# First layer's edge pass: order of TensorE's work, and which PSUM buffers it shares

## The edit

The feature product waits for `keyed`, counted up when the key addition ends, and no longer for `multiplied`. `multiplied` is counted up by the multiplication itself and no longer by an instruction behind the second add. The query product gets two PSUM buffers, `p_e` moves into the second half of the bank of `p_l`, and TensorE's `emit` does the products of quad c + 1 first and the sums of quad c - 8 behind them.

```diff
-    PER = RQ0 * 7 + RQ0 // LQ0 * 5
+    PER = RQ0 * 5 + RQ0 // LQ0 * 5
...
-        p_q = pb("p_q", [P, QS, D])
+        p_q = [pb(f"p_q{u}", [P, QS, D]) for u in range(2)]
...
-        p_e = pb("p_e", [P, 512])
+        p_e = p_l[:, 256:512]
...
                     # VectorE, add(t)
-                        v.settle(but=1 if live(i, c) and t < 3 else 0)
+                        v.settle(but=1 if live(i, c) and t == 2 else 0)
...
                     # VectorE, emit(c)
-                        v.did(V.tensor_tensor(key, key, p_t[:, :, :], ALU.add))
+                        V.tensor_tensor(key, key, p_t[:, :, :], ALU.add).then_inc(keyed, 1)
                     add(0)
                     if live(i, c):
-                        v.settle(but=1 if live(i, a) else 0)
+                        dve.wait_ge(keyed, nth0(i, c + 1))
                         dve.wait_ge(queries, nth0(i, c + 1))
-                        v.did(V.tensor_tensor(key, key, p_q[:, :, :], ALU.mult))
+                        V.tensor_tensor(key, key, p_q[c % 2][:, :, :], ALU.mult).then_inc(multiplied, 1)
                     add(1)
                     if live(i, c):
-                        v.settle(but=1 if live(i, a) else 0)
-                        dve.sem_inc(multiplied, 1)
+                        dve.wait_ge(multiplied, nth0(i, c + 1))
...
                     # TensorE, edge(c)
-                        pe.wait_ge(multiplied, nth0(i, c))
+                        pe.wait_ge(keyed, nth0(i, c))
                     M(p_t[:, :, :].rearrange("p t d -> p (t d)"), feat[c % 4][:, :], wbd[:, :, :].rearrange("p t d -> p (t d)"),
                       start=True, stop=True).then_inc(times, 1)
                     pe.wait_ge(oht_built, nth0(i, c + 1))
+                    if i is not None or c >= 2:
+                        pe.wait_ge(multiplied, nth0(i, c - 1))
                     for t in range(QS):
-                        last = M(p_q[:, t, :], oht[c % 3][:, t * P:(t + 1) * P], qm[:, bass.ds(of[t], 1), 0:D], start=True, stop=True)
+                        last = M(p_q[c % 2][:, t, :], oht[c % 3][:, t * P:(t + 1) * P], qm[:, bass.ds(of[t], 1), 0:D], start=True, stop=True)
...
                 def emit(i, c):     # TensorE
                     w = c - LAG0 - 1
+                    if live(i, c + 1):
+                        edge(i, c + 1)
                     if live(i, w):
                         pe.wait_ge(scaled, nth0(i, w + 1))
...
                             last.then_inc(sums, 1)
-                    if live(i, c + 1):
-                        edge(i, c + 1)
                     if c % LQ0 == 0 and live(i, c - LQ0):
                         g = c - LQ0
                         pe.wait_ge(leveled, group(i, g, 1, 1))
+                        if i is not None or g >= LQ0:
+                            pe.wait_ge(spread, group(i, g))
```

More of the change, by code:

```diff
@@ L996, in edges0 @@
         oht_built, times, queries, points = sem("oht_built"), sem("times"), sem("queries"), sem("points")
-        multiplied, squared = sem("multiplied"), sem("squared")
+        keyed, multiplied, squared = sem("keyed"), sem("multiplied"), sem("squared")
         rooted, leveled, turned, maxed, exps = sem("rooted"), sem("leveled"), sem("turned"), sem("maxed"), sem("exps")
```

## The computation

```python
q_dst = Q[dst] + rel_q[edge_type].reshape(-1, H, DH)
k_src = K[src] + rel_k[edge_type].reshape(-1, H, DH)
v_src = V[src] + rel_v[edge_type].reshape(-1, H, DH)
k_src = k_src + (time_emb @ Wt + bt).reshape(-1, H, DH)      # the feature product
euclid = jnp.sum(q_dst * k_src, axis=-1) / np.float32(np.sqrt(DH))
...
euclid = euclid * decay
man_dist = jnp.linalg.norm(m[src] - m[dst], axis=-1)[:, None]
hyp = -hyp_beta[None, :] * man_dist * decay
logits = alpha * euclid + (1.0 - alpha) * hyp
seg_max = jax.ops.segment_max(logits, dst, num_segments=n)
ex = jnp.exp(logits - seg_max[dst])
denom = jax.ops.segment_sum(ex, dst, num_segments=n)
attn = ex / denom[dst]
agg = jax.ops.segment_sum(v_src * attn[..., None], dst, num_segments=n).reshape(n, D)
```

## Baseline

| what | value |
|---|---|
| median of 3 runs | 3489.39 us |
| profiled execution | 3508.95 us, its span 3507.1 us |
| busy over the whole span: PE, DVE, ACT, POOL | 72%, 72%, 33%, 53% |
| busy in 900 to 1100 us (200 us): PE, DVE, ACT, POOL | 171.14, 175.68, 102.54, 147.05 us |
| granted clock, DMA share there | 1.00, 0.67 |
| the adds (L1134), 700 to 1500 us | 585 of 294 ns; 15.8 us idle before them, ended by DVE L1183, DVE L1188 and issue |
| ACT idle before the evictions (L1242), 700 to 1500 us | 160.4 us, of which 149.0 us ended by the sums (L1308) |
| PE idle before the feature product (L1284), 700 to 1500 us | 116.3 us, ended by VectorE's semaphore instruction of L1154 |

### Profiler output for the unedited kernel

How to read it: one execution, slowest core, us unless ns; L and a number is a source line. 1 busy time by engine, 2 the same in 40 slices (tenths; PEclk the granted TensorE clock), 3 DMA queues, 4 the chain that set the end, 5 groups by cost and what they waited for, 6 DMA issues and landing times. The chain is left out here.

```text
span 3507.1 us, 61828 instructions
## 1 busy us (share of the span) xinstructions
PE 2539.2 (72%) x13376; PEld 1954.0 (56%) x13377; DVE 2527.1 (72%) x6096; ACT 1145.9 (33%) x3924; POOL 1849.8 (53%) x1845
## 2 busy tenths in 40 slices
PE   5888688888888888887268856666676666766253
PEld 3556466666666666665234435565566565656242
DVE  6323388888888888888555546777778777777568
ACT  1323255555555555554035521111111111111105
POOL 1000277777777777773000037777777777777002
PEclk9788799999999999998579988888888888888555
DMA  5145676666666666664101133334333333334301
GB/s 101 40 116 164 169 208 193 195 188 187 186 186 188 186 187 188 185 189 85 56 3 29 29 68 80 85 78 85 79 79 79 80 79 78 79 85 58 57 0 37
DMA packets 264683, 389.63 MB, mean 111 GB/s; under 512 B 80619, under 2 KB 179246, under 8 KB 260800
## 3 DMA queue, kind: packets, MB, share of 16 engines
q0 software_dynamic: 87584, 242.80, 27.2%
q1 hardware_dynamic: 164140, 138.87, 16.1%
q10 hardware_dynamic: 12788, 6.19, 0.7%
HBM read 346.60 MB, written 41.01 MB: 111 GB/s over the span
## 5 line engine op out<-in xcount | busy, mean ns | idle before, releaser
L1802 POOL DMA_INDIRECT pair<-d_table,e_idx x896 | 895.4, 999 | 727.6 <-ACT e_idx L1925 454.8
L1090 POOL DMA_INDIRECT pair<-d_table,e_idx x896 | 897.2, 1001 | 317.5 <-issue 257.0
L1976 PE MATMUL e_p_x<-pair,iden 128*128 128x264 f32 x896 | 339.3, 466 | 237.6 <-DVE e_oht L1829 109.5
L1944 ACT COPY pair<-e_p_r 122x264 f32<-122x264 f32 x448 | 167.4, 378 | 873.2 <-PE e_p_r L2002 850.7
L2002 PE MATMUL e_p_r<-pair,e_oh 128*122 128x132 f32 x1792 | 291.6, 313 | 153.1 <-DVE pair L1858 153.1
L1284 PE MATMUL e_p_t<-e_wbd,e_feat 128*128 128x512 f32 x448 | 244.2, 627 | 194.7 <-DVEq L1154 164.9
L2002 PEld LDWEIGHTS e_p_r<-pair,e_oh 128*122 128x122 f32 x1792 | 255.1, 213 | 180.8 <-issue 153.9
L1978 PEld LDWEIGHTS e_p_x<-big,e_oht 128*128 128x128 f32 x1792 | 325.2, 225 | 45.1
L1978 PE MATMUL e_p_x<-big,e_oht 128*128 x1792 | 323.0, 310 | 0.0
L1976 PEld LDWEIGHTS e_p_x<-pair,iden 128*128 128x128 f32 x896 | 164.9, 229 | 259.0 <-issue 131.1
L1288 PEld LDWEIGHTS e_p_q<-big,e_oht 128*128 128x128 f32 x1792 | 236.4, 192 | 107.5 <-issue 107.5
(11 more groups left out here) (363 smaller groups left out, 4442.4 us busy)
## 6 DMA issues: line engine op xcount, KB each, us to landing
pair<-d_table,e_idx POOLq DMA_INDIRECT x1792, 2.6
e_node<-d_node SPq DMA_DIRECT2D x112, 240.0 KB
e_node<-d_node SPq DMA_DIRECT2D x28, 960.0 KB
d_table<-tab_kmv SPq DMA_DIRECT2D x54, 360.0 KB, 4.0
e_feat<-in_edge_attr SPq DMA_DIRECT2D x896, 16.0 KB
e_gate<-d_gate SPq DMA_DIRECT2D x448, 8.1 KB
d_decay<-pair SPq DMA_DIRECT2D x7, 512.0 KB, 4.4
e_decay<-d_decay SPq DMA_DIRECT2D x56, 64.0 KB
```

Source lines behind the costliest of these rows:

```text
L1090: nc.gpsimd.indirect_dma_start(rows[:, c % RQ0 * QS + t, 0:3 * D], None, k.d_table0, bass.IndirectOffsetOnAxis(ap=idx[c // LQ0 % 3][:, c % ...
L1802: nc.gpsimd.indirect_dma_start(rows[:, r, :], None, k.d_table1, bass.IndirectOffsetOnAxis(ap=idx[c // LQ % 2][:, c % LQ * QS + t:c % LQ * ...
L1976: M(x[:, 2 * h:2 * h + 2, 0:W], k.iden[:, :], rows[:, r + 2 * h:r + 2 * h + 2, :], start=True, stop=False)
```

## On the chip

New time over old: 1.0336, so slower.

| | before | changed |
|---|---|---|
| median of 10 runs | 3499.85 us | 3617.62 us (3609.39 to 3624.44) |
| ratio | | 1.0336, 95% interval 1.0314 to 1.0357 |
| profiled execution, its span | 3508.95, 3507.1 us | 3610.22, 3608.4 us |
| adds (L1134) in 700 to 1500 us | 585 | 524 |
| VectorE busy in 900 to 1100 us | 175.68 us | 161.95 us |

The change costs 118 us, over twice the 52 us that were forecast. The whole loss lies in the edge pass: its first key addition starts at 424.77 us before and at 402.52 us after, its last at 1628.13 and 1726.75 us. From the first to the last it is 1203.4 us before and 1324.2 us after, 120.9 us more.

What follows compares the result with a forecast made beforehand. VectorE was taken to bound the edge pass. Each of 56 groups of four quads was to lengthen by 1.0 us, 56 us, less 4 us for saved instructions, giving 3540 us, range 3490 to 3572 us.

Steps and rivals of the forecast that it cites:

- only one semaphore instruction per quad goes: On VectorE in the edge pass: the only instruction saved, 0.02 us per quad, some 4 us in all.
- The order of TensorE's work: Edge pass: sums behind products delay the eviction that VectorE's next first add awaits; 0.8 to 1.3 us per four quads, 56 us.
- The extra wait of up to 0.5 us through TensorE's register loads: VectorE's first add after the 5.33 us quad: up to 0.5 us if those loads, once in four quads, delay TensorE's products.
- the gathers have several quads of lead: Gathers in the edge pass: their rows come free some 4 us later, but several quads of lead cover that.
- The benefit: TensorE in the edge pass: 116.3 us of idle before the feature product is slack, so shortening it does not set the end.

## Looking back

### Why the forecast had the side right and the size wrong

The forecast was 3540 us with a range up to 3572 us, 52 us slower; the kernel took 3617.62 us, 118 us slower.

**The main cause, which the forecast did not have: the loop's code.** The change takes 24 instructions out of VectorE's stream ahead of the loop over twelve quads, so the loop begins elsewhere, and from then on its code is loaded anew in every iteration. There are 184 packets on the instruction queue where there were 125, 4.86 us of standstill at the loop's head where there were 1.92 us, behind it a TensorE at half clock (a feature product of 2.07 us) and one more wait of VectorE, 1.63 us. With filler (semaphore increments on VectorE that nothing waits for) that moves the loop's code back, and nothing else, the changed kernel took 3557.1 us, 60.5 us less, and the packets were gone; in the profiled executions the edge pass fell from 1324.2 to 1254.7 us. With filler that moves it away in the untouched kernel before, that kernel lost 45.6 us, its pass grew by 35.7 us, and it got the packets, the standstill and the slow matmuls; with 256 increments in place of 160 it had none of them, and its pass was as long as before.

The step of the forecast that failed is the sentence that on VectorE only one semaphore instruction per quad goes, worth 0.02 us each and some 4 us in all. Three instructions per quad went, 36 in the loop. Their own worth was small, as forecast: quads without a wait went from 4.57 to 4.54 us and from 5.33 to 5.30 us. What the forecast put at nothing, without a reason, is what their removal does to the place of the code behind them, and that was the larger part of the loss. None of its rows showed VectorE at the loop's jump.

**The order of TensorE's work: right in mechanism and in size.** The forecast said that with the sums behind the products the first add of the quad after the short one (4.57 us) waits 0.8 us for the eviction, and that the other quads of four have room; it put 1.0 us on each group of four, 56 us in all. The changed kernel's timeline has 0.85 us there. With the code moved back an iteration takes 68.4 us, 2.8 us more than the mean before, 0.9 us per group, and the kernel 52.4 us more than before, its pass 51.3 us. Adding one quad later, with the order kept, took the wait away and brought back 26.9 us (30.0 us of the pass). Of the 21.3 us by which that pass is still longer than before, as much as 22 us (14.1 us in 800 us, over the 1225 us of the pass) stands against a wait for the distances, which stand behind the late evictions on ScalarE. The extra wait of up to 0.5 us through TensorE's register loads did not come.

The order and the place of the code also make each other worse. Where the code is loaded anew, an iteration of the untouched kernel took 2.7 us more, about the 2.9 us of the longer standstill; in the changed kernel it took 4.9 us more, as there the slow TensorE makes the eviction late and the add waits for it.

**But the order is not alone at that limit.** With the sums put back in front, and the code in place, the kernel was only 12.6 us faster than with them behind, and still 39.9 us over the kernel before. In its profiled execution the edge pass was 26.9 us longer than before; some of the rest is the filler's, which costs time outside the pass. In the pass the gathers now set the pace: 1090 ns each on GpSimd where they took 1006 ns, and both TensorE (100.2 us in 800) and VectorE (28.9 us) waited for rows. Putting back the feature product's late start as well changed nothing that can be measured (3538.92 us), and the change's buffers alone cost nothing (ratio 1.000). What is left is VectorE's new counting: the key addition and the multiplication count their own semaphores up, and the increment behind the second add is gone. The forecast had said that the gathers have several quads of lead. That looked at when a gather may start, not at GpSimd's own time: four times 1006 ns and the 0.3 us behind each make 5.2 us of each quad of 5.47 us, and at 1090 ns it is 5.56 us, with nothing left. The 0.1 us over the old quad make 22 us in 224 quads, most of the 26.9 us. The two costs do not add up, since the two limits, 51 and 27 us over the old pass, hide each other.

**The benefit: rightly put at nothing.** TensorE's idle time before the feature product was slack, and neither its earlier start nor the second bank brought time in any run.

By the Trainium skill, page Runtime: NRT & Kernel Launch, section Instruction fetch mechanics, most engines hold two pages of 256 instructions, and a branch to outside them has to wait for a DMA. By that rule a loop of 383 instructions fits only where it begins in the first half of a page, and one of 347 within the first 165 or so. The runs agree as far as they go: in the untouched kernel 256 increments did no harm and 160 did, and in the changed one 32 ahead of the loop mended it. The two places 820 (no stall) and 796 (stall) fit the rule only if a page begins between them. That is inferred, as no run measured where the pages begin.

What stays open: why gathers get slower with VectorE's new counting. The long ones nearly all begin around a VectorE multiplication with both inputs in SBUF. But in the kernel before, 36 gathers began in that stretch too and one of them was long, so the meeting alone does not explain it. It was not tried either whether the counting alone, in the kernel before, loses as much.

### What to carry to other kernels

Taking instructions out, or putting them in, ahead of a long hardware loop moves the loop's code, and that can cost more than the change itself: look at the instruction queue's packets and at the issue gap of the loop's first instruction, before and after, and if they grew, move the loop with filler before judging the change. Read a steady stage over a whole iteration, its jump included, not over a stretch in its middle. And where two engines lie within 5% of each other, work out each one's own time per unit of work: a wait that is taken away, or an engine slowed by 8%, leads straight to the next.

### What the runs showed of the hardware

- Semaphore increments on VectorE that nobody waits for made a kernel 60.5 us faster (80 of them), another 45.6 us slower (256, of which 160 ahead of the loop) and the same one 17.6 us slower (256, all ahead of it; its edge pass kept its 1203 us).
- A loop whose code has to be loaded anew costs its engine 2.9 us more at the jump (4.86 against 1.92 us), and TensorE, idle for 4.67 us by it, comes back at half its clock: 2.07 us for a feature product of 1.1 us.
- A gather's issue on GpSimd takes 0.95 us in most cases. In the kernel with VectorE's new counting and the old order it took 1.7 to 2.0 us in 70 of the 79 cases where it began around the start of a VectorE multiplication of 128x512 elements with both inputs in SBUF; in the kernel before it took over 1.5 us in one of 36.
